# Two gated blocks on one core: the second batch's first group opens its last layer between the attention tiles, and the first expert's weights load beside the first batch's attention

## The diff under test

Between the second batch's tiles 4 to 7, its first group now does the cross attention's softmax, the first norm, the cross attention and the start of the second norm; the first batch's steps move one tile forward or back to make room. The rings of PSUM banks follow written orders, and the last one has five banks. Moments and roots have their own slot for each batch. The first expert's high blocks are issued beside the first batch's tiles, with their negations between tiles 2 to 5 there and the low blocks behind; the views that are still read then are moved out of its space.

```diff
-        (T1_v, T2_v, q1T_v, ln2_g_s, ln2_b_s, b1_rows_v, invT_v, h_v, ...
+        (T1_v, q1T_v, invT_v, T2_v, ln2_g_s, ln2_b_s, b1_rows_v, h_v, ...
-        HIGH_SETS = ((0, 1), (2, 3), (4,), (5, 6), (7,))
+        HIGH_SETS = ((0,), (1, 2), (3, 4), (5, 6), (7,))
+        BESIDE_ORDER = (
+            (0, "pT", 0), (0, "pT", 1), (0, "att", 0), (0, "att", 1), (0, "nT", 0), (0, "nT", 1), (0, "pre", 0),
+            (0, "pre", 1), (0, "ff", 0), (0, "ff", 1), (1, "pT", 0), (1, "att", 0), (0, "n4T", 0), (0, "n4T", 1),
+            (0, "logits", 0), (0, "logits", 1))
...
 GpSimd
+            EARLY_LOWS = ((0, 0),) * 5 + ((0, 1), (1, 3), (3, 4))
+            load_high(0)
             for t in range(TB + 2, NT):
                 row_codes(t)
+                load_low(*EARLY_LOWS[t - TB])
...
+            load_low(4, 8)
+            d_rsqrt(0, 0, 3)
+            d_rsqrt(1, 0, 0)
+            d_rsqrt(0, 1, 3)
+            load_low(8, 12)
+            d_rsqrt(1, 0, 1)
+            pool.wait_ge(c_acc, TB * B)
+            load_high(EARLY)
+            d_rsqrt(1, 1, 0)
+            load_high(EARLY + 1)
+            add_bias(1, 0)
+            d_rsqrt(1, 1, 1)
+            add_bias(1, 1)
+            load_low(12, 16)
...
 ScalarE
             for i in range(1, TB):
                 c_exponential(0, i)
+                if 2 <= i < 2 + EBLK:
+                    negate(i - 2, i - 1)
                 c_copy_pT(0, i)
...
                     elif i == 5:
+                        d_exponential(b, 0)
                         d_relu_norm3(y, 0)
                     elif i == 6:
+                        d_copy_pT(b, 0)
                         d_relu_norm3(y, 1)
...
-            for part in (d_exponential, d_copy_pT):
-                for g in range(GB):
-                    part(y, g)
-            negate(BESIDE, EARLY * EBLK)
+            d_exponential(y, 1)
+            d_copy_pT(y, 1)
+            for g in range(GB):
+                d_copy_n4T(y - 1, g)
+            negate(BESIDE, BESIDE + 3)
             d_copy_nT(y, 0)
             d_copy_pre(y, 0)
+            negate(BESIDE + 3, EARLY * EBLK)
 VectorE
                     c_tile(b, i)
                     if i < 2:
                         d_end_norm2(y, i)
+                    elif i == 2:
+                        d_leaky_relu(y, 0)
                     elif i == 3:
-                        d_leaky_relu(y, 0)
+                        d_leaky_relu(y, 1)
+                        d_add_second(y, 0)
                     elif i == 4:
-                        d_leaky_relu(y, 1)
-                        d_fed_forward(y, 0)
+                        norm_start(y, 0)
+                        d_add_second(y, 1)
+                        d_shift_scores(b, 0)
                     elif i == 5:
-                        d_fed_forward(y, 1)
+                        norm_start(y, 1)
                         d_end_norm3(y, 0)
                     elif i == 6:
                         d_end_norm3(y, 1)
                         d_to_stream(y, 0)
+                        norm_start(b, 0)
+                    elif i == 7:
                         d_to_stream(y, 1)
-                    elif i == 7:
                         d_norm4(y, 0)
                         d_norm4(y, 1)
+                        d_norm1_to_norm2(b, 0)
                 c_attended(b, TB - 1)
...
+            d_shift_scores(y, 1)
+            for g in range(GB):
+                d_low(y - 1, g)
+            norm_start(y, 1)
+            d_end_norm2(y, 0)
+            d_norm1_to_norm2(y, 1)
             d_leaky_relu(y, 0)
+            d_end_norm2(y, 1)
+            for g in range(GB):
+                d_logits(y - 1, g)
             d_fed_forward(y, 0)
 TensorE
+                elif b and i == 6:
+                    d_probsT(b, 0)
+                elif b and i == 7:
+                    d_attention(b, 0)
                 pe.wait_ge(c_pT, TB * b + i + 1)
...
             y = B - 1
+            d_probsT(y, 1)
+            for g in range(GB):
+                d_norm4T(y - 1, g)
+            d_attention(y, 1)
+            for g in range(GB):
+                d_gate_logits(y - 1, g)
             d_norm2T(y, 0)
             d_first(y, 0)
+            d_second(y, 0)
             d_norm2T(y, 1)
-            d_second(y, 0)
             d_first(y, 1)
             d_second(y, 1)
```

More of the change, by code:

```diff
@@ L103, in gated_blocks_kernel @@
         stats = keep("stats", [P, G, 6])
-        moments = keep("moments", [P, NG, G, 2])
-        rstd = keep("rstd", [P, NG, G])
+        moments = keep("moments", [P, NG + GB, G, 2])
+        rstd = keep("rstd", [P, NG + GB, G])
         expert_b1 = keep("expert_b1", [P, E * HC])
@@ L164, in gated_blocks_kernel @@
         beta_s = sb3("beta_s", [P, D])
-        (T1_v, T2_v, q1T_v, ln2_g_s, ln2_b_s, b1_rows_v, invT_v, h_v, q1_v, ln1_g_s, ln1_b_s, b2_s, parts_v,
+        (T1_v, q1T_v, invT_v, T2_v, ln2_g_s, ln2_b_s, b1_rows_v, h_v, q1_v, ln1_g_s, ln1_b_s, b2_s, parts_v,
          *small_v, first_rest_v) = carve(
-            [H, H, 2 * H, H, H, H // 2, NT * P // 2, NG * G * D, NG * G * D // 2, D, D, D, NT * 8] + [16] * 19
+            [H, 2 * H, NT * P // 2, H, H, H, H // 2, NG * G * D, NG * G * D // 2, D, D, D, NT * 8] + [16] * 19
             + [5 * EW // 2 - 4 * H - 2 * H - H // 2 - NT * P // 2 - NG * G * D - NG * G * D // 2 - 3 * D - NT * 8
                - 16 * 19], unloaded)
+        assert 3 * H + NT * P // 2 == EW // 2
         T1 = T1_v.bitcast(BF16).rearrange("p (c h) -> p c h", c=DC)
@@ L398, in gated_blocks_kernel, with __init__, use @@
         class Ring:
[L402 to L415, removed]
+            def __init__(self, name, first, size, order):
+                self.first, self.size, self.order = first, size, order
+                self.full = [sem(f"{name}_full{k}") for k in range(size)]
+                self.read = [sem(f"{name}_read{k}") for k in range(size)]
+            def use(self, b, g, what, half=0):
+                return self.order.index((b, what, g, half))
             def bank(self, *which):
@@ L434, in fill @@
                 return self.bank(*which), self.full[n % self.size]
[L437 to L446, removed]
         A_SIZES = {"hT": 2, "scores": 1, "pT": 1, "att": 2, "qT": 1}
-        A_ORDER = [(what, g, half) for what, g in (
+        A_ORDER = [(0, what, g, half) for what, g in (
             ("hT", 0), ("hT", 1), ("scores", 0), ("scores", 1), ("pT", 0), ("pT", 1), ("att", 0), ("att", 1),
@@ L452, in gated_blocks_kernel, with d_ring, d_slot @@
             ("qT", 0), ("qT", 1)) for half in range(A_SIZES[what])]
[L453 to L462, removed]
+        a_ring = Ring("a_ring", 0, 6, A_ORDER)
+        D_SIZES = {"pT": 1, "att": 2, "nT": 2, "pre": 2, "ff": 2, "n4T": 2, "logits": 1}
+        assert B == 2 and GB == 2
+        BESIDE_ORDER = (
+            (0, "pT", 0), (0, "pT", 1), (0, "att", 0), (0, "att", 1), (0, "nT", 0), (0, "nT", 1), (0, "pre", 0),
+            (0, "pre", 1), (0, "ff", 0), (0, "ff", 1), (1, "pT", 0), (1, "att", 0), (0, "n4T", 0), (0, "n4T", 1),
+            (0, "logits", 0), (0, "logits", 1))
+        LAST_ORDER = (
+            (1, "pT", 1), (1, "att", 1), (1, "nT", 0), (1, "pre", 0), (1, "ff", 0), (1, "nT", 1), (1, "pre", 1),
+            (1, "ff", 1), (1, "n4T", 0), (1, "logits", 0), (1, "n4T", 1), (1, "logits", 1))
+        beside_ring, last_ring = (
+            Ring(name, first, size, [(b, what, g, half) for b, what, g in order for half in range(D_SIZES[what])])
+            for name, first, size, order in (("beside", 5, 3, BESIDE_ORDER), ("last", 0, 5, LAST_ORDER)))
+        def d_ring(b, g, what):
+            return beside_ring if (b, what, g) in BESIDE_ORDER else last_ring
+        def d_slot(b, g):
+            return GB + GB * b + g
         def cols(ap, n):
@@ L685, in _ @@
             hidden_rstd(TB + G, G)
+            load_high(0)
             for t in range(TB + 2, NT):
                 row_codes(t)
+                load_low(*EARLY_LOWS[t - TB])
             def d_rsqrt(b, g, n):
                 pool.wait_ge(d_moments[g], 4 * b + n + 1)
-                rsqrt(rstd[:, GB + g, :], moments[:, GB + g, :, 1], 1.0, L1_EPS if n < 3 else LN_EPS,
+                rsqrt(rstd[:, d_slot(b, g), :], moments[:, d_slot(b, g), :, 1], 1.0, L1_EPS if n < 3 else LN_EPS,
                       minus_half[:], d_rstd[g])
@@ L699, in add_bias @@
                 pool.dma_start(out=acc[:, b, g, :, :], in_=rows4(f2b_s[:]), accum_op=ALU.add).then_inc(d_bias[g], 16)
-            for b in range(B + 1):
-                if 0 < b < B:
-                    for g in range(GB):
[L704 to L741, removed]
@@ L742, in _ @@
-            load_low(26, EARLY * EBLK + LATE)
+            for g in range(GB):
+                c_rsqrt(1, g)
+            for g in range(GB):
+                d_rsqrt(0, g, 0)
+            pool.wait_ge(f_fin, NT)
+            for n in range(1, 3):
+                load_high(n)
+            for g in range(GB):
+                d_rsqrt(0, g, 1)
```

(121 more changed lines are left out.)

## What the kernel has to compute

```python
x = x + tanh(g_xattn[0]) * xattn0(layernorm(x), ctx)
x = x + tanh(g_ffn[0])   * ternary_ffn(layernorm(x))
x = x + tanh(g_xattn[1]) * xattn1(layernorm(x), ctx)
x = x + tanh(g_ffn[1])   * moe(layernorm(x))          # 8 experts, top 2

def xattn1(inp, ctx):
    att   = causal_attention(inp)
    norm  = layer_norm(att + inp, gamma, beta)
    norm2 = layer_norm(attention(queries=att, keys_values=ctx) + norm, gamma, beta)
    ff    = leaky_relu(norm2 @ W1 + b1, 0.2) @ W2 + b2
    return relu(layer_norm(ff + norm2, gamma, beta))
```

## Baseline

| what | value |
|---|---|
| median of three runs | 715.17 us (708.48 to 716.53) |
| the profiled execution: its own time, its span | 713.64 us, 711.9 us |
| mean granted TensorE clock | 0.854 |
| TensorE busy | 553.0 us (78%) |
| VectorE busy | 466.4 us (66%) |
| ScalarE busy | 302.0 us (42%) |
| GpSimd busy | 283.1 us (40%) |
| first batch's tiles end, in the span | about 250 us |
| first expert product | 461.44 us |

### Its profile

How to read it: one execution, slowest core, us unless ns; L and a number is a source line. 1 busy time by engine, 2 the same in 40 slices (tenths; PEclk the granted TensorE clock), 3 DMA queues, 4 the chain that set the end, 5 groups by cost and what they waited for, 6 DMA issues and landing times.

```text
span 711.9 us, 13865 instructions
## 1 busy us (share of the span) xinstructions
PE 553.0 (78%) x4107; PEld 389.6 (55%) x4108; DVE 466.4 (66%) x1226; ACT 302.0 (42%) x637; POOL 283.1 (40%) x275
## 2 busy tenths in 40 slices
PE   4968675498599859898857360699999999999990
PEld 2856133244366546565634250377777777777760
DVE  3798499726575389358597868646666666666660
ACT  2665686255844332345452532033333333333330
POOL 2252542201311027303553753316555655556531
PEclk9679566569799979999956855699999999999996
DMA  8701800000000009905896999602222222222324
GB/s 264 228 1 61 118 1 0 1 0 1 0 1 0 1 0 167 188 1 56 87 204 99 126 149 173 81 23 47 47 47 45 45 45 45 45 45 45 45 32 133
DMA packets 48148, 48.04 MB, mean 67 GB/s; under 512 B 6030, under 2 KB 42090, under 8 KB 47947
## 3 DMA queue, kind: packets, MB, share of 16 engines
q0 software_dynamic: 33216, 31.36, 32.2%
q1 hardware_dynamic: 14891, 16.16, 7.0%
HBM read 50.70 MB, written 11.47 MB: 87 GB/s over the span
## 4 chain that ended last, share of the span: by engine, by line
PE 56%; DVE 19%; ACT 7%; issue 6%; DMA 4%; DVEq 4%; SPq 1%; ACTq 1%; POOL 0%; POOLq 0%
PE ps L2232 15%; PE ps L1778 15%; PE ps L2240 9%; PE ps L2242 4%; PE ps L2029 3%; DVE stats L1180 3%; DMA sum_rows<-rows_out,dst_now 2%; PE ps L1965 2%; DVE EWS L1332 2%; DVE EWS L1334 2%; DMA res<-in_x_dram 1%; DVE EWS L1323 1%; PE ps L2216 1%; PE ps L1961 1%; DVE acc L1411 1%
## 5 line engine op out<-in xcount | busy, mean ns | idle before, releaser
L2232 PE MATMUL ps<-xT,EWS 128*128 128x128 bf16 x1872 | 158.3, 220 | 2.3 <-issue 1.3
L2232 PEld LDWEIGHTS ps<-xT,EWS 128*128 x1872 | 130.5, 98 | 40.7 <-issue 4.1
L1159 ACT ACTIVATE hid<-ps,expert_b 128x128 f32<-128x128 f32 x312 | 84.7, 382 | 158.8 <-PE ps L2232 158.8
L783 POOL DMA_INDIRECT sum_rows<-rows_out,dst_now x39 | 92.0, 2359 | 93.6 <-DVE src_now L1699 47.2
L2240 PE MATMUL ps<-EWS,hid 128*128 x312 | 117.9, 381 | 2.1 <-DVE hid L1708 1.5
L2242 PE MATMUL ps<-EWS,hid 128*128 x312 | 85.0, 273 | 0.0
L1689 DVE COPY xT<-ps 128x512 bf16<-128x512 bf16 x39 | 16.6, 424 | 54.9 <-PE ps L2216 54.9
L597 POOL TENSOR_SCALAR rstd<-moments 128x4 f32<-128x4 f32 x28 | 6.8, 244 | 113.3 <-DVEq L1184 113.1
L652 POOL TENSOR_SCALAR EWS<-EWS 128x1024 bf16<-128x1024 f32 x16 | 17.5, 1094 | 83.3 <-ACT EWS L950 75.8
L774 POOL DMA_INDIRECT rows_in<-split_rows,src_now x39 | 38.5, 988 | 29.9 <-DVE src_now L1699 19.2
L1708 DVE TENSOR_TENSOR hid<-hid 128x1024 bf16<-128x1024 f32 x39 | 47.8, 1225 | 2.9
(11 more groups left out here) (273 smaller groups left out, 1082.4 us busy)
## 6 DMA issues: line engine op xcount, KB each, us to landing
EWS<-in_L_ffn_W_dram POOLq DMA_DIRECT2D x64, 256.0 KB, 8.9
res<-in_x_dram SPq DMA_DIRECT2D x4, 512.0 KB, 9.0
res<-EWS POOLq DMA_DIRECT2D x4, 512.0 KB, 9.7
acc<-f2b_s POOLq DMA_DIRECT2D x4, 512.0 KB, 7.9
split_rows<-EWS SPq DMA_DIRECT2D x4, 512.0 KB, 9.7
sum_rows<-res SPq DMA_DIRECT2D x4, 512.0 KB, 11.1
EWS<-in_L_ffn_w_dram SPq DMA_DIRECT2D x1, 1024.0 KB, 10.1
stage_in<-in_L_ffn_w_dram SPq DMA_DIRECT2D x1, 1024.0 KB, 12.2
```

The source lines that it names most:

```text
L783: pool.indirect_dma_start(out=sum_rows, out_offset=bass.IndirectOffsetOnAxis(ap=dst_now[:, u:u + 1], axis=0), in_=rows_out[:, u, :], in_of ...
L1159: last = act.activation(hid[:, v, m * P:(m + 1) * P], bank(2 + 2 * v + m // 4)[:, (m % 4) * P:(m % 4 + 1) * P], ACT.Gelu_apprx_tanh, bias= ...
L2232: last = pe.matmul(dst, lhsT, rhs, start=(n == 0), stop=(n == len(terms) - 1))
```

## Expected

It took the second batch's tiles as run on TensorE, then one serial VectorE stretch with TensorE mostly idle. Terms -6 - 2 + 1 = -7 us took 715.2 to 708 us, range 699 to 717.

## Measured

Change in run time: -1.0%.

| | before | after |
|---|---|---|
| median, runs beside each other | 713.86 us (4 runs, 708.48 to 716.53) | 704.24 us (4 runs, 701.59 to 706.97) |
| ratio | 1 | 0.9896, 95% interval 0.9853 to 0.994 |
| the profiled execution: its own time, its span | 713.64 us, 711.9 us | 706.97 us, 705.2 us |
| mean granted TensorE clock | 0.854 | 0.863 |
| TensorE, VectorE busy | 553.0, 466.4 us | 544.4, 465.1 us |

What follows compares the result with a forecast made beforehand.

Steps and rivals of the forecast that it cites:

- -6 for the opening: Last layer, second group's last addition: near 394.5 us instead of 400.70, a gain of 6 us.
- -2 for the tiles: Second batch's tiles: leaky relu and additions in earlier tiles may return 2 of 3 us TensorE idled at 323 to 345.
- +1 for the load: First batch: loading the first expert beside it costs perhaps 1 us, as four ScalarE negations stand between tiles.
- The first leaky relu of the last layer: First group behind the second batch's tiles: its leaky relu comes near 376 us, 10 us earlier than 386.29.
- VectorE was to leave the tiles 6 us behind 350: End of second batch's tiles: VectorE leaves some 6 us later than 350, tile 7 carrying about 16 us of its work.
- The named way to a slower kernel: Tile 7: VectorE's backlog holds second group's scores over 16 us while GpSimd's loads hold a root: 724 us; slower 0.12.
- give back 4 us of the 10: Last layer: second group's transposes stand behind the first group's second product, which gives back 4 us.
- The net of 6 us: Second group's last addition in the last layer: near 394.5 us, a gain of 6 us; the 27 us to routing stay.
- The path from routing to the first expert product: Between routing and the expert stage: the path (427.63 to 461.44) stays; weight loads neither gain much nor bind.

## Afterwards

### Why the prediction was right

The main cause of the measured outcome, 704.24 us against 713.86 (ratio 0.9896), is the first group's opening between the second batch's tiles. With that alone, the first expert's weights loaded as before, the kernel took 702.96 us against 710.72 (0.9872, interval 0.9833 to 0.991); with the early load alone it took 711.49 us against the same 710.72 (1.0007, interval 0.9975 to 1.0039). From the last copy of values ahead of the second batch's tiles to the last layer's first leaky relu, VectorE waited 33.05 us before and 25.43 us after: the edit fills 7.6 us in which VectorE waited. Up to 2.0 of them may be another part of the same edit: before, VectorE waited 2.0 us for the first batch's gate logits ahead of the second batch's softmax, and now their addition stands behind the first leaky relu. No run separates the two. The prediction was 708 us, 7 us less than the kernel before, from a sum of -6 for the opening, -2 for the tiles and +1 for the load. It gave 0.47 to a gain of over 1% and 0.41 to a change within 1%; the measured 1.04%, with an interval from 0.6 to 1.5%, does not decide between these two.

- The first leaky relu of the last layer was to come 10 us sooner. Right: measured from the last copy of values ahead of the second batch's tiles it came after 93.94 us instead of 104.22, 10.3 us sooner: 7.6 us of waiting filled and 2.7 us of work put behind it. The largest part of the filling lies between 345 and 356, where VectorE now works 10.12 of the 11 us and worked 5.45.
- VectorE was to leave the tiles 6 us behind 350, with about 16 us of work in tile 7. Right: the next softmax opened at 356.37, and VectorE worked from 340.58 to there with hardly a gap. This lateness has no cost of its own: with 8 us of that work moved behind the next softmax, that softmax opened 6.2 us sooner, yet the first leaky relu came within 0.2 us of where it was and the kernel took 704.49 us. The named way to a slower kernel was this backlog holding the second group's scores by over 16 us while GpSimd's loads hold a root. The backlog held them for 7 us, from the end of the last tile's product at 349.09. A root was held, but little: VectorE waited 1.7 us for a root that GpSimd made behind four loads (from 390.4 to 392.05), while TensorE's second product for the second group, which the next additions need, ran until 394.15 anyway.
- The second group was to give back 4 us of the 10, because its transposes stand behind the first group's second product. Nearly right in size: its leaky relu gained 6.84 us of the 10.28, so 3.4 were given back, and with the transposes put ahead again it came 3.0 us sooner. The cause was named in part: 1.7 of these 3.0 us are the first group's second product, which took 5.41 us at a granted clock of 0.68 ahead of the transposes and 3.72 us at 1.00 behind them. The net of 6 us became 6.9 us at routing in the changed kernel (138.65 us behind that copy, 145.56 before) and 6.5 us with the opening alone (139.09).
- The tiles were to return 2 us. Wrong as a term of the sum: the last tile's last product did end sooner, 66.7 us behind that copy instead of 68.2, but VectorE, not this product, then set when the next softmax could open, so nothing of it was added to the gain.
- The early load was to cost 1 us beside the first batch. Wrong: from the first batch's copy of values to the second's it was 100.04 us with the load and 99.98 without. This term and the one of the tiles, off by 1 and 2 us in opposite directions, partly cancelled in the sum; that much of the agreement is luck.
- The path from routing to the first expert product was to stay. Right: 33.53 us instead of 33.81. The weight loads did not bind although the stage became shorter: GpSimd had issued the last of them by 441.75 and then waited 7.19 us for VectorE's list of rows.

```profile
439.15 2.60 POOL L606 DMA_DIRECT2D EWS<-in_L_ffn_W_dram  x2
448.94 1.14 POOL L772 DMA_INDIRECT rows_in<-split_rows,src_now  x1 [7.19 <-DVE src_now L1708]
```

This is the timeline of the changed kernel: L606 issues the last low blocks, L772 is the first gather of rows.

That the median lies 4 us under the prediction is in part no property of the change. The prediction subtracted its 7 us from 715.17, the median of three runs; the 13 runs of the kernel before beside the experiments have a median of 710.72. In the six traces the last copy of the first batch's values, ahead of every step whose order the diff changes, starts anywhere between 174.92 and 182.34 us, so executions scatter by several us before the change can act.

### What to carry to other kernels

When a serial tail on one engine follows a stretch bound by another engine, look in the windows for time in which the tail's engine waits inside that stretch: work moved there is worth the waiting that it fills, here 7.6 us, and not its own length. Whether the moved work delays the next step inside the stretch matters little as long as the same engine has to do all of it ahead of the first step that counts; try that by moving it behind and looking at that step, not at the one in between. And before two parts of a change are priced by a total, read both from a mark behind the stages that neither touches: here the executions' scatter ahead of the mark, 7 us, was as large as the effect.

### What the runs showed of the hardware

Sixteen products of the same shape took 3.72 us at a granted clock of 1.00 and 5.41 us at 0.68. Windows of the kernel with the second group's transposes put ahead of the first group's second product: two stretches of small products, the first group's first and second product, and the second group's second one:

```profile
353.53:357.30 3.77, 3.77 (x21) 3.77 (x22) 3.58 (x11) 1.97 (x4) 1.49 (x3) 0.58 0.96 134
357.30:363.60 6.30, 6.29 (x50) 5.84 (x48) 5.91 (x16) 4.27 (x6) 3.77 (x6) 0.99 1.17 224
364.36:371.02 6.66, 6.66 (x10) 2.83 (x11) 5.53 (x18) 0.69 (x1) 2.61 (x3) 0.55 1.19 250
373.09:376.81 3.72, 3.72 (x17) 3.31 (x18) 0.21 (x3) 1.74 (x3) 1.65 (x3) 1.00 0.76 124
382.96:388.37 5.41, 5.40 (x16) 4.10 (x16) 2.36 (x5) 5.41 (x7) 3.98 (x4) 0.68 1.21 127
```

TensorE had stood idle for nearly 9 us ahead of the first stretch, which ran at 0.58, mostly at the lower of the two levels (1.2 GHz). The next stretch, of products for the cross attention, 32 products of 8 columns for the gate logits, and transposes, ran at 0.99, so almost all at the upper level (2.4 GHz). Then the clock fell: the first group's first product ran at 0.55, although TensorE had been busy for 6.29 of the 6.30 us of the stretch ahead of it. The Trainium skill, "TensorE: Matmul & The Clock Gate", Part 1, says of the clock that "the default state is throttled, and activity releases the throttle"; the traces agree for the rise, 0.58 behind the long idle time and 0.99 in the work that followed, but the fall to 0.55 came behind a stretch in which TensorE was hardly idle.

Nor does the wait just ahead of a product tell its level. The second group's second product, in the kernel before and with the early load alone, which have the same order of products and the same wait of 2.22 us there:

```profile
396.94:400.66 3.72, 3.72 (x16) 2.96 (x16) 2.36 (x5) 3.72 (x5) 2.93 (x3) 1.00 1.06 123
389.40:394.81 5.41, 5.41 (x16) 4.09 (x16) 2.36 (x5) 5.41 (x7) 1.61 (x2) 0.68 1.25 129
```

In the six traces this product took 3.72 us three times and 5.41 us three times. From the second leaky relu to routing it was 31.9 to 32.3 us in the first three and 33.2 to 33.3 us in the others, so single traces of this stage differ by over 1 us by this product's clock.

A transfer that adds a bias to 512 KB landed late behind other loads of the same queue. In the kernel with the second group's transposes put ahead, GpSimd issued it at 364.61, 3.5 us behind the issue of four weight loads, and it landed 12.1 us later. VectorE's wait of 3.5 us ended with it, but most of that wait was also for the product to be added, which ended at 376.81; the late landing cost about half a us, an estimate from that end and from the additions, which took 1.29 us from 376.74. The chain of waits there:

```profile
364.61 12.11 DMA acc<-f2b_s
```

The two bias transfers of the second batch took 5.5 and 6.4 us in the kernel before, the first of them issued 8.0 us behind the loads. With the opening alone the longer one took 14.4 us, and VectorE waited 4.0 us; with VectorE's backlog moved behind the tiles it took 12.8 us, and VectorE waited 2.6 us. In both the second leaky relu came within 0.3 us of the changed kernel's, measured from the last copy of values ahead of the tiles, so nothing was lost by then. In the changed kernel, where it took up to 11.6 us, nobody waited. The Trainium skill, "DMA: Bandwidth & Descriptors", section "SWDGE vs HWDGE vs iDMA", states that only one queue is allocated for the transfers that GpSimd issues; that fits a transfer behind loads on one queue, but no run here put the bias on another one, so the cause of the late landing is argued and not shown.
